# Order of the first transfers in a two-layer graph kernel

### What is the reference?

```
xn = _layernorm(x, axis=-1)
x = x + _L0_gnn_ref(xn, edge_index_t, ...) + _L0_mix_ref(xn[None], ...)[0]
# _L0_mix_ref: q, k, v = split(x @ w_qkv); elu(q)+1, elu(k)+1; kv = k^T v; out = (q kv) z @ w_out + b_out
# _L0_gnn_ref: e = exp(leaky_relu(s[src] + t[dst])); sum over the edges of e * emb[dst], / sum of e
```

### What was edited?

ScalarE's queue issues x first and the clear once x has landed. SyncE's queue issues the K, V weights as soon as the index rows have landed, and the other weights once the clear has landed. AHEAD goes from 12 to 6 groups, and three groups instead of two are spread and counted per tile from the third tile on; a group is two pairs of columns of keys or one, as PAIRS lists them, and the sum of PAIRS stays 85.

```diff
-PAIRS = [2] * 37 + [1] * 11
-AHEAD = 12
+PAIRS = [2] * 35 + [1] * 15
+AHEAD = 6
...
         act.wait_ge(s["row"], 80)
+        for p0, p1 in SPLIT:
+            act.dma_start(env.X[p0:p1, :, :], x.rearrange("(t p) d -> p t d", p=P)[p0:p1, :, :]).then_inc(s["x"], 16)
         act.wait_ge(s["zero"], 1)
+        act.wait_ge(s["x"], 32)
         act.dma_start(self.counts.cnt.rearrange("(p k a) o -> p k (a o)", p=128, k=ZC),
                       env.zero[:, :].bitcast(F16).unsqueeze(1).to_broadcast([128, ZC, 2 * N])).then_inc(s["clear"], 16)
-        for p0, p1 in SPLIT:
-            act.dma_start(env.X[p0:p1, :, :], x.rearrange("(t p) d -> p t d", p=P)[p0:p1, :, :]).then_inc(s["x"], 16)
         self.ln.act(act)
...
             if t >= 2:
-                self.count(dve, 2)
+                self.count(dve, 3)
...
             if t:
                 kv(t - 1)
+            if t >= 2:
+                self.rows(pe, 1)
         kv(T - 1)
...
                 start.sp(sp)
-                sp.wait_ge(start.s["x"], 32)
-                mix_w.start(sp)
+                sp.wait_ge(start.s["row"], 80)
+                mix_w.start(sp, 0, 1)
+                sp.wait_ge(start.s["clear"], 16)
+                mix_w.start(sp, 1)
                 gat_w.start(sp)
```

### What does the profiler show before the change?

How to read it: one execution, slowest core, us unless ns; L and a number is a source line. 1 busy time by engine, 2 the same in 40 slices (tenths; PEclk the granted TensorE clock), 3 DMA queues, 4 the chain that set the end, 5 groups by cost and what they waited for, 6 DMA issues and landing times. The chain is left out here.

```text
span 2722.8 us, 39477 instructions
## 1 busy us (share of the span) xinstructions
PE 2478.7 (91%) x10692; PEld 1541.0 (57%) x10692; DVE 1863.3 (68%) x4304; ACT 1377.1 (51%) x3812; POOL 1106.8 (41%) x877
## 2 busy tenths in 40 slices
PE   5999899999799999999944999999999989959869
PEld 3564348644366666666623666666666646534453
DVE  5573744342589899898977999999999933323582
ACT  1110311101188888888834888888888820001310
POOL 6777310000066666666602666666666510000000
PEclk9998998899799999999966999999999999869888
DMA  7000122021165555555523454444444420020001
GB/s 235 2 2 2 47 52 73 0 86 36 51 162 161 160 161 160 161 160 160 155 39 87 113 111 100 96 96 95 96 96 96 86 63 1 1 75 1 0 1 38
DMA packets 270078, 225.75 MB, mean 83 GB/s; under 512 B 170161, under 2 KB 213935, under 8 KB 269924
## 3 DMA queue, kind: packets, MB, share of 16 engines
q0 software_dynamic: 157760, 135.99, 19.5%
q1 hardware_dynamic: 110181, 82.47, 12.7%
q10 hardware_dynamic: 2063, 6.40, 0.8%
HBM read 203.59 MB, written 62.09 MB: 98 GB/s over the span
## 5 line engine op out<-in xcount | busy, mean ns | idle before, releaser
L1660 PE MATMUL pey<-W2Ek,erT 128*125 128x512 f16 x2040 | 468.6, 379 | 0.0
L1660 PE MATMUL pey<-W2Ev,erT 128*125 128x512 f16 x2040 | 468.4, 379 | 0.0
L1446 POOL DMA_INDIRECT hg<-hidden_k,srci x170 | 221.6, 1304 | 438.4 <-POOLq L1258 384.6
L1660 PEld LDWEIGHTS pey<-W2Ek,erT 128*125 128x125 f16 x2040 | 272.9, 136 | 136.5 <-issue 0.4
L1660 PEld LDWEIGHTS pey<-W2Ev,erT 128*125 128x125 f16 x2040 | 272.3, 136 | 136.1 <-DVE erT L1486 0.2
L1446 POOL DMA_INDIRECT hg<-hidden_v,srci x170 | 207.9, 1223 | 320.5 <-DVE ehs L1475 224.7
L1475 DVE TENSOR_TENSOR ehs<-peh,hg 125x512 f32<-125x512 f32 x340 | 235.1, 692 | 100.5 <-PE peh L1642 87.3
L1589 ACT ACTIVATE esq<-ehs 125x512 f32<-125x512 f32 x340 | 214.2, 630 | 139.2 <-DVE ehs L1475 139.2
L1453 POOL DMA_INDIRECT eqg<-queries,dsti x170 | 206.0, 1212 | 148.3 <-DVE logits L1518 147.1
L1459 POOL DMA_INDIRECT aggregate<-etot,scati x170 | 231.3, 1361 | 69.4 <-issue 49.3
L1600 ACT ACTIVATE er<-pet,edge_bek,edge_gk 128x125 f32<-128x125 f32 x680 | 250.8, 447 | 0.6 <-PE pet L1650 0.6
(11 more groups left out here) (385 smaller groups left out, 4170.0 us busy)
## 6 DMA issues: line engine op xcount, KB each, us to landing
ef<-in_edge_attr SPq DMA_DIRECT2D x340, 64.0 KB, 4.6
edr<-in_dst SPq DMA_DIRECT2D x170, 61.0 KB
counts<-shared ACTq DMA_DIRECT2D x1, 3750.0 KB, 13.0
aggregate<-shared SPq DMA_DIRECT2D x1, 2937.0 KB, 21.0
shared<-counts SPq DMA_DIRECT2D x10, 273.4 KB
counts<-cnum,cidx POOLq DMA_INDIRECT x170, 2.6
hg<-hidden_k,srci POOLq DMA_INDIRECT x170, 5.6
eqg<-queries,dsti POOLq DMA_INDIRECT x170, 5.4
```

Of the source, the lines that this page charges most:

```text
L1446: g.indirect_dma_start(out=hg[:, u, :], out_offset=None, in_=tab[mode][:, :], in_offset=bass.IndirectOffsetOnAxis(ap=env.srci[:, c:c + 1], ...
L1660: last = pe.matmul(py[u % 2][0:P, :], rT[:, u, r, sl(k)], W2[:, w2, k, :], start=(k == 0 and r == w2), stop=(k == KC - 1 and r == 1))
```

### How long did it take before?

| what | value |
|---|---|
| time, median of 3 runs (range) | 2720.42 us (2720.1 to 2723.14) |
| the profiled execution: its time, its span | 2724.45 us, 2722.8 us |
| TensorE busy, share of the span | 2478.7 us, 91% |
| clear of the count table: size, issued at, issue to landing | 3750.0 KB, 5.72 us, 13.0 us |
| input rows x: size of the two parts, issued from | 2240.0 KB and 260.0 KB, 6.37 us |
| K, V weights: size, issued from, issue to landing | 2048.0 KB, 31.04 us, 9.5 us |
| scatters: number, first start, last start | 170, 19.0 us, 274.2 us |
| SyncE waits for x before the weights | 27.6 us |

### What was predicted before the run?

Transfers bound the start, then TensorE sets the pace. A first K product 10.4 us earlier, less 6.5 us for keys spread between products, leaves 3.9 us: 2716.5 us, between 2710 and 2721.5.

### Faster or slower?

Change in run time: +0.15%.

| | before | after |
|---|---|---|
| time, median (range), 22 runs each | 2721.83 us (2719.5 to 2724.73) | 2725.41 us (2722.16 to 2731.63) |
| after / before, 95% interval | | 1.0015 (1.0009 to 1.0022) |
| span of the profiled execution | 2722.8 us | 2723.9 us |

The change makes the kernel slower by 3.6 us by the medians; the interval of the ratio stands for 2.4 to 6.0 us.

A forecast was written before the change was run, and what follows sets the result against it.

The forecast's parts named there:

- x and the K, V weights would land near 24 us: Kernel start: 4548 KB in proportion to 6250 KB in 25.3 us take 18.4 us, so the norm starts 7 us earlier.
- the first K product would come 10.4 us earlier: Kernel start: norm start to the second tile's transposes takes 6.0 us, so this product starts near 30 us, before 40.54.
- 12 pairs of keys spread in TensorE's busy time: Between TensorE's products, with no idle time there: 6 groups of two pairs at 1.09 us each cost 6.5 us.
- a gain of 3.9 us: Whole kernel: 10.4 us earlier start less 6.5 us of spreading, with nothing later taking it back.
- The step that failed: Count table: clear lands near 36 us, scatters run about 17 us later, loads start at 294 us, still in time.
- the forecast 301 us: First use of the count table: when it would be wanted, against 304.92 us before.
- the strongest way to a slower kernel: Clear or scatters slip some 10 us more, table waited for last, end near 2727 us; slower by over 0.2%: chance 0.08.

### Why was the prediction wrong?

**Main cause.** The kernel is slower because the count table in HBM now comes too late. Its clear was moved behind the input rows, so the 170 scatters start at 37.9 instead of 19.0 us, the loads of the table are issued at 301.3 instead of 277.0 us, and TensorE, which before found the table loaded, waits 10.7 us for it. In the two profiles the part of the layer that uses the table ends 3.6 us later (364.88 against 361.29 us); the medians of the timed runs differ by 3.6 us (the interval of the ratio stands for 2.4 to 6.0 us). What shows the cause is two further runs. With 20 scatters left out of the changed kernel, so that the table is ready in time, it took 2721.5 us, 0.9999 (0.9990 to 1.0008) of the time before, while the same scatters left out of the old kernel changed nothing that the timing resolves (2723.2 us, 0.9993 to 1.0011). With the scatters alone started late in the old kernel, by 25.6 us, it took 2733.7 us, 11.2 us more by the ratio.

**What held.** The prediction said that x and the K, V weights would land near 24 us, that the first K product would come 10.4 us earlier, and that 12 pairs of keys spread in TensorE's busy time would take 6.5 us of it back. Measured were 26.1 us for x (the weights had landed by 17.8 us), 8.65 us (7.7 us against a second profile of the old start) and 6.65 us, and TensorE reached its last products ahead of the table 2.3 us earlier where 3.9 us were forecast. No timing resolved the head start of 2.3 us: with 20 scatters left out the median is only 0.5 us under that of before. That the time stayed within 0.2% of before, which was given a chance of 0.54, owes nothing to the path of the forecast: a gain of 3.9 us was forecast, and a loss of 3.6 us came.

**The step that failed** is the one that held the count table to be in time although its clear and its scatters start later: "the scatters, issued one after another without a wait between, begin and end about 17 us later ... it still fits, with little to spare". Three terms of it were too small, and all on one side:
- The start: 18.9 us later instead of 17, since the clear is issued only when x has landed, at 26.15 us and not near 24. The forecast had scaled the time of the loads with their bytes; but while they moved 252 GB/s from 19 to 22 us, they moved 61 GB/s from 22 to 25 us, and this slow end is there before the change too (13 GB/s from 28 to 31 us), so it did not shrink with the bytes. Beside x, the K, V weights took 12.1 us to land, and 9.5 us where they were issued after x, beside the scatters. The Trainium skill, "DMA: Bandwidth & Descriptors", section "Issuing engines are not separate DMA queues", says that transfers issued by different engines run on the same 16 engines and interleave; the trace agrees with it: x with the weights, 4548 KB, took 20.4 us, against 25.3 us for clear and x, 6250 KB.
- The scatters do wait: 2.2 us for a count, since after the first 24 columns no key is counted until the third tile.
- The scatters get slower: they used to be over at 275 us, about half-way through the graph attention's first products (257 to 291 us), and now run through all of them. Beside VectorE's work there every second one takes 1.52 to 1.65 us instead of 1.19 us, and the last one 2.16 us; all 170 together take 3.6 us more than before. The prediction had no term for it.

Together these are 24.3 us (18.9 + 2.2 + 3.6 - 0.3 of issue gaps, rounded) in place of 17. The first use of the table came 6.3 us after its loads were issued (301.34 to 307.61 us), so with 17 us it would have come at 294.0 + 6.3 = 300.3 us, just in time for the forecast 301 us; with 24.3 us it came at 307.6 us, where TensorE's head start would have allowed 304.9 - 2.3 = 302.6 us. Before, the loads could have been issued 21.6 us later without a wait (304.92 - 6.27 - 277.02). The forecast delay of 17 us and the forecast head start of 3.9 us together used 20.9 us of that, so almost nothing was kept for errors of either. The direction of the loss was the one named as the strongest way to a slower kernel, a slip of the clear and the scatters; it had put that slip at some 10 us and the end at 2727 us, and 7 us of slip were enough for 2725.4 us.

**The order or the counting?** With the order of the transfers alone changed and the old counting kept, the kernel took 2725.9 us (ratio 1.0012, 1.0003 to 1.0021), as slow as the whole change. TensorE was then 7.6 us ahead and waited 14.95 us for the table. So the new order costs the time, and the later counting only shifts which engine idles: it uses up 6.65 us on TensorE that the late table would have taken anyway.

### What carries over to other kernels?

A transfer that looks like a nuisance at the start (a clear that delays the inputs) can be the head of a long serial chain whose end is far away: follow it to its last reader before moving it. When the chain's producer is delayed and its reader is made earlier, both draw on the same slack, and the slack must be larger than their sum. Here the chain is 170 scatters, issued one after another every 1.5 us, and in no run was a late start made up. Its first link should then go out first, or the chain be shortened; no run here tried a kernel that does so and keeps the earlier x.

### What did the runs show of the hardware?

An indirect scatter that lasts 1.19 us by itself lasted 1.52 to 1.65 us where a VectorE operation from SBUF to SBUF with one tensor input fell into its first half (a 125x125 tensor-scalar of 0.28 us at 281.38 us, inside the scatter from 280.89 us). This holds for all ten such operations in the changed kernel, and the scatters between them, which met a tensor-tensor and a scalar-tensor-tensor operation (at 282.86 and 283.59 us), took 1.19 us. It seems to work the other way too: in the kernel before four of these tensor-scalars came later in a scatter, 0.7 to 1.1 us after its start, and took 0.54 to 0.56 us themselves, against 0.28 us for the six that met no scatter. The Trainium skill, "SBUF — State Buffer", section "Who interferes with whom", says that copies and tensor-scalar operations in their two-port modes can block the GpSimd core, which writes the descriptors of such transfers; the trace fits this, but the scatter grew by 0.44 us, more than the 0.28 us of the operation, and no run here took that operation away, so the link is argued and not shown.

The start of one and the same instruction sequence differs by up to 1 us between executions: the first K product came at 40.54 us in the profile of the kernel before and at 39.60 us in that of the same kernel with 20 later scatters left out, and at 31.89 and 32.40 us in the corresponding two profiles of the changed kernel. A gain of that size cannot be read from one trace each.

Scatters beside the loads seem to delay them. In the old kernel with its scatters held back until 44.6 us the norm started at 29.58 us and the first K product at 37.42 us; in the two profiles of the old start with scatters from 19 us on the norm started at 31.05 and 30.78 us, and the product at 40.54 and 39.60 us. This stands on one trace, so it is not shown; if it holds, 2 to 3 us of the 8.65 us that the first K product gained came from the late scatters and not from the order of the loads.
